# Extra bf16 matmuls ahead of and inside a sigmoid recurrence, and a preloaded activation table

### What does this kernel compute?

```python
# layer 0: x + windowed attention (3x3), then a top-2-of-8 expert layer, with residuals
# layer 1: a 27-tap convolution over channels, iterated 20 times, then this:
def _L1_ffn_ref(x, W, V, gamma, beta):
    Wx = jnp.einsum('bti,hi->bth', x, W)
    flat = Wx.reshape(B * T, H)
    ...
    Wx = ((flat - mean) * jax.lax.rsqrt(var + BN_EPS) * gamma + beta).reshape(B, T, H)
    Vt = V.T
    def step(yt, wx_t):
        yt = jax.nn.sigmoid(wx_t + yt @ Vt)
        return (yt, yt)
    y0 = jnp.zeros((B, H), dtype=Wx.dtype)          # B = 8 images, H = 128
    _, ys = jax.lax.scan(step, y0, jnp.swapaxes(Wx, 0, 1))
    return jnp.swapaxes(ys, 0, 1)
```

### What does the change do?

TensorE gets 24 matmuls (bf16, 128x128 weights, 512 columns) after the two that clear the scan's banks, and one more of them behind the four of each step. All write PSUM bank 7, which nothing reads in the scan, and wait for no semaphore. ScalarE's Sigmoid table is loaded by an explicit instruction ahead of its loop. That loop now holds all steps: the peeled first pair is gone, and in its place GpSimd clears the first half of the state buffer and raises `out_ready` by 2, so every count of that semaphore is 2 higher.

```diff
@@ -57,6 +57,7 @@
 QBLK = 32
 QUARTERS = BLK // QBLK
 PAIR = 2 * QBLK
+WARM = 24
 
 
 def program(nc, x_halo, valid, w_qkvT, w_projT, b_proj, ln1_g, ln1_b, ln2_g, ln2_b, router_w, router_b,
@@ -271,15 +272,15 @@
                 sp.dma_start(out.rearrange("b c t -> c b t")[:, :, bass.ds(at, BLK)], outb)\
                     .then_inc(S["out_stored"], 16)
             load_wx(0, 0, False)
-            load_res(0, 0, False)
+            load_res(2, 0, False)
             if n_blocks > 1:
                 with sp.Fori(0, n_blocks - 1) as n:
                     at = sp.snap(n * BLK)
                     quarters = sp.snap(n * QUARTERS + QUARTERS)
                     load_wx(quarters, at, True)
-                    load_res(quarters, at, True)
+                    load_res(sp.snap(n * QUARTERS + QUARTERS + 2), at, True)
                     store(at)
-            sp.wait_ge(S["out_ready"], QUARTERS * n_blocks)
+            sp.wait_ge(S["out_ready"], QUARTERS * n_blocks + 2)
             store((n_blocks - 1) * BLK)
             sp.wait_ge(S["out_stored"], 16 * n_blocks)
 
@@ -324,26 +325,33 @@
                         m = pe.matmul(psZ[32 * g:32 * g + 32, h, IMGS * j:IMGS * (j + 1)], v_rec[:, 32 * g:32 * g + 32],
                                       prev, start=False, stop=True, skip_group_check=True)
                     m.then_inc(S["step_mm"], 1)
+
+                    busy()
+
+            def busy():
+
+                pe.matmul(ps[:, 7, :], ident_b[:], spread[:, 0:4, :], start=True, stop=True, skip_group_check=True)
+            for _ in range(WARM):
+                busy()
             with steps_loop(pe, 0, n_blocks * BLK // PAIR) as n:
                 steps(n, 0)
                 steps(n, 1)
 
         def scan_act(ac):
-            def steps(n, h, first):
-                if not first:
-                    ac.wait_ge(S["out_ready"], 2 * n + h - 1)
+            def steps(n, h):
+                ac.wait_ge(S["out_ready"], 2 * n + h + 1)
                 for j in range(QBLK):
                     ac.wait_ge(S["step_mm"], (2 * n + h) * QBLK + j + 1)
                     ac.activation(y[:, h, j, :], psZ[:, h, IMGS * j:IMGS * (j + 1)], ACT.Sigmoid).then_inc(S["y_ready"], 1)
-            steps(0, 0, True)
-            steps(0, 1, True)
-            with steps_loop(ac, 1, n_blocks * BLK // PAIR) as n:
-                steps(n, 0, False)
-                steps(n, 1, False)
+            ac.preload_act_table(ACT.Sigmoid)
+            with steps_loop(ac, 0, n_blocks * BLK // PAIR) as n:
+                steps(n, 0)
+                steps(n, 1)
 
         def scan_pool(pl):
 
             pl.memset(scan_fill, 0.0).then_inc(S["fill_ready"], 1)
+            pl.memset(y[:, 0], 0.0).then_inc(S["out_ready"], 2)
             pl.memset(y[:, 1], 0.0).then_inc(S["y_ready"], 1)
 
             def add(n):
```

### Where does the old version spend its time?

The page is one execution under the profiler, slowest core; times in us unless marked ns, Lnnn a source line. Parts: engine busy times, 40 slices in busy tenths (PEclk is TensorE's granted clock), DMA queues, the critical chain, the costliest instruction groups (busy, mean ns, idle before and its releaser), DMA issues.

```text
span 8906.3 us, 159947 instructions
## 1 busy us (share of the span) xinstructions
PE 6574.7 (74%) x56757; PEld 3436.9 (39%) x56757; DVE 5249.8 (59%) x8044; ACT 2303.6 (26%) x6466; POOL 3670.7 (41%) x2668
## 2 busy tenths in 40 slices
PE   6888888888888888888888888888744444444444
PEld 2444444443444344434444444444333333333333
DVE  6878888888878878787888888887600000000000
ACT  1222222222222222222222222222122333233322
POOL 4555555555556555555555555555400000000000
PEclk8888888888888889888888888888855555555555
DMA  0000000000000000000000000000000000000000
GB/s 13 11 11 16 11 11 11 16 11 11 11 16 11 11 11 16 11 11 11 16 11 11 11 16 11 11 11 16 9 23 21 21 20 20 21 21 21 21 21 16
DMA packets 149312, 128.84 MB, mean 14 GB/s; under 512 B 16024, under 2 KB 116512, under 8 KB 149280
## 3 DMA queue, kind: packets, MB, share of 16 engines
q1 hardware_dynamic: 149280, 128.43, 4.7%
HBM read 78.07 MB, written 50.33 MB: 14 GB/s over the span
## 4 chain that ended last, share of the span: by engine, by line
PE 39%; issue 31%; DVE 22%; ACT 4%; DMA 2%; POOL 2%; DVEq 1%; SPq 0%; POOLq 0%; ACTq 0%
PE ps L539 7%; PE ps L747 5%; DVE prod_d L1062 5%; PE ps L626 4%; PE ps L784 4%; PE ps L816 3%; PE ps L703 2%; DMA out<-hs 2%; PE ps L597 1%; DVE win L1286 1%; DVE win L1275 1%; PE ps L746 1%; PE ps L687 1%; POOL hs L353 1%; PE ps L550 1%
## 5 line engine op out<-in xcount | busy, mean ns | idle before, releaser
L324 PE MATMUL ps<-hs,v_rec 128*32 128x8 f32 x32768 | 1212.0, 212 | 1225.5 <-ACT hs L337 1220.3
L290 DVE TENSOR_SCALAR ps<-hs,tiny 128x256 f32<-128x256 f32 x128 | 93.1, 728 | 2309.3 <-ACT hs L337 2303.1
L324 PEld LDWEIGHTS ps<-hs,v_rec 128*32 128x32 f32 x32768 | 824.6, 140 | 1613.6 <-ACT hs L337 1607.6
L486 POOL TENSOR_TENSOR prod_p<-q,k_pad 128x512 f32<-128x512 f32 x768 | 1224.7, 1623 | 520.4 <-PE ps L626 511.8
L337 ACT ACTIVATE hs<-ps 128x8 f32<-128x8 f32 x4096 | 729.6, 178 | 1711.4 <-PE ps L324 1708.8
L353 POOL TENSOR_TENSOR hs<-hs 128x256 f32<-128x256 f32 x128 | 108.8, 850 | 2331.7 <-ACT hs L337 2331.7
L1275 DVE TENSOR_TENSOR ev<-ps,v_pad 128x512 f32<-128x512 f32 x1280 | 839.0, 685 | 220.9 <-PE ps L703 220.9
L703 PE MATMUL ps<-eT,spread 120*128 120x512 bf16 x1600 | 610.8, 435 | 375.4 <-DVE win L1275 361.6
L474 POOL TENSOR_TENSOR rs<-var,minus_half 128x4 f32<-128x4 f32 (+1 forms) x256 | 324.3, 1267 | 1362.4 <-DVE var L1033 1324.3
L784 PE MATMUL ps<-win,wproj 128*128 128x512 f32 x1152 | 703.1, 695 | 202.8 <-DVE win L1286 200.1
L1062 DVE TENSOR_TENSOR prod_d<-q,k_pad 128x512 f32<-128x512 f32 x832 | 778.0, 965 | 5.9 <-ACT q L877 5.9
(11 more groups left out here) (206 smaller groups left out, 11174.7 us busy)
## 6 DMA issues: line engine op xcount, KB each, us to landing
xh<-x_halo SPq DMA_DIRECT2D x64, 384.0 KB, 3.2
xres<-x_halo SPq DMA_DIRECT2D x64, 256.0 KB, 3.4
xb_scratch<-xb SPq DMA_DIRECT2D x64, 256.0 KB, 3.5
wx_scratch<-wx SPq DMA_DIRECT2D x64, 256.0 KB, 2.0
hs<-wx_scratch SPq DMA_DIRECT2D x32, 512.0 KB, 3.9
hs<-xb_scratch SPq DMA_DIRECT2D x32, 512.0 KB, 4.1
out<-hs SPq DMA_DIRECT2D x32, 512.0 KB, 4.9
ok<-valid SPq DMA_DIRECT2D x64, 20.0 KB, 1.7
```

The lines of the kernel that those rows point to most:

```text
L324: m = pe.matmul(psZ[32 * g:32 * g + 32, h, IMGS * j:IMGS * (j + 1)], v_rec[:, 32 * g:32 * g + 32], prev, start=False, stop=True, skip_grou ...
L486: pl.tensor_tensor(rows(prod_p[:, n % POOL_RING, :]), rows(q[:]), head_shift(k_pad, SEQ[BY_POOL[n]]), ALU.mult).then_inc(S["prod_pool"], 1)
```

### How long did it take before?

| | |
|---|---|
| time, median of 3 runs | 8908.23 us (8902.82 to 8909.92) |
| profiled execution: time / span | 8908.03 us / 8906.3 us |
| mean granted TensorE clock over the span | 0.77 of full |
| busy over the span: TensorE / VectorE / ScalarE / GpSimd | 74% / 59% / 26% / 41% |
| first matmul of step 0 (timeline) | 6469.17 us |
| last Sigmoid starts (timeline) | 8901.57 us |

### What happened to the run time?

Faster: a run takes 2.1% less time than it did.

The changed kernel takes 8714.92 us (8710.78 to 8718.41, 4 runs) against 8905.90 us before (4 runs, one more than above): a ratio of 0.9785, 95% interval 0.9773 to 0.9797. That is 191 us less, where 530 us less were forecast, and the time lies above the range's upper end of 8520 us.

The account below looks back on a forecast made before the run. The scan was taken as one serial chain of TensorE, ScalarE and handovers, 0.59 us a step; 4096 times 0.13 us saved makes 530 us less, with the first step about 3 us later: 8380 us, between 8270 and 8520 us.

Parts of the forecast that it names:

- The clock will rise and stay: TensorE in the scan: four small matmuls and the extra one keep it busy, so the clock goes from 0.50 to 1.00.
- The clock shrinks the step's 0.30 us of matmuls to 0.16 to 0.18 us: TensorE's part of each scan step, scaled by 0.54; a step becomes 0.46 us, 530 us less over 4096 steps.
- The forecast's 0.54: Share of its low-clock time that an f32 matmul pair took at the high clock, 1.12 against 2.08 us; applied to the step.
- The extra matmul fits the gap: TensorE in each scan step: the filler, 0.22 us and its weight load, ends within a 0.29 us gap, little to spare.
- The milder miss: Scan steps: the filler holds up the next step by some 0.03 us, kernel at about 8500 us; no chance of its own.
- The forecast's 0.22 us: Full-clock time of one 512-column bf16 matmul behind another: two ended 0.60 us after the start, one alone takes 0.38 us.
- The 24 matmuls cost 3 us: Ahead of the scan, where TensorE idles 5.2 us: they take 7 to 9 us, first step about 3 us later.
- The preload of the table gives nothing: ScalarE ahead of the scan: it loads its table in idle time before and after the change, so no gain.
- The strongest way to the other side: Scan: clock stays 1.2 GHz, filler about 0.43 us plus load, step some 0.73 us, about 9480 us; slower given 0.07.

### Why the forecast of 530 us less came out as 191 us less

The main cause is that the four small matmuls of a step, on which the next step waits, hardly follow the clock. The change did raise TensorE's granted clock from 0.50 to 1.00 for the whole recurrence, but a step went from 0.593 to 0.545 us only, and steps at the high clock without the extra matmul took the same 0.545 us. Over 4096 steps that is 195 us, less about 4 us for a later start.

- **The clock will rise and stay: right, for half of the reason.** The forecast took the busier TensorE of a step with one more matmul to be enough, and named the 24 leading ones only for what they cost; that the change had them was luck as far as this reason goes. The windows show 1.00 throughout, but with the 24 leading matmuls taken away the clock stayed at 0.50 and the kernel took 9619 us, slower than before by 8%. With the matmul in the steps taken away the clock fell after five steps and the kernel took 8909 us, as before. The gain needs both parts.
- **The clock shrinks the step's 0.30 us of matmuls to 0.16 to 0.18 us: wrong, and this step failed.** The measured group went to 0.25 us, a factor of 0.83. The forecast's 0.54 came from an f32 matmul of 512 columns (2.08 us at the low clock, 1.12 us at the high one); the step's matmuls have 8 columns. What they cost is two passes, one after the other, and the way of the last result out to ScalarE.

The rows give the split. Durations of single passes in the scan (line, engine, count, shortest, median and longest in ns), before and then after:

```profile
L324 PE MATMUL ps<-hs,v_rec x13488: 201/210/223, 7000.0 to 8000.0; 128*32 128x8 f32 x199
```

```profile
L325 PE MATMUL ps<-hs,v_rec x14648: 176/184/197, 7000.3 to 8000.0; 128*32 128x8 f32 x198
```

A pass of eight columns takes 201 to 223 ns at the low clock and 176 to 197 ns at the high one: 25 ns less, not half. Matmul ends are modelled, so the split goes by starts. By the starts of single records in the two traces, medians over the steps after 7000 us, a step's last matmul starts 0.095 us after its first at the low clock and 0.073 at the high one, and ScalarE starts 0.268 and 0.242 us after that. So roughly half of the 0.05 us is the second pass starting earlier, and half a shorter way out. A step at the high clock is then 0.07 us to the last matmul's start, 0.24 us of way out, 0.18 us of activation and 0.05 us back, and the last two are the same at either clock.

The Trainium skill, "TensorE: Matmul & The Clock Gate", section "Single matmul latency", gives the latency of a lone bf16 matmul on the full array as (219 + N)/1.2 ns at the low clock and (398 + N)/2.4 ns at the high one, with a constant part only about 10% apart. By that page a matmul of N = 8 falls by an estimated 20 ns, from 189 to 169 ns; the traces agree in kind for the step's f32 passes, with 25 ns by the modelled ends and 26 ns (0.268 to 0.242 us) from the last matmul's start to ScalarE's.

- **The extra matmul fits the gap: right, with little room.** At the high clock, steps with nothing in front of them took the same 0.545 us, and a second 512-column matmul in each step added 0.172 us of its 0.22 us, so one leaves about 0.05 us. The milder miss that was named, a step held up by 0.03 us, is not what happened. The forecast's 0.22 us took 0.38 us for one matmul alone, which this line from before the scan shows:

```profile
6253.18 0.38 PE L703 MATMUL ps<-eT,spread 120*128 120x512 bf16 x1
```

- **The 24 matmuls cost 3 us: nearly.** Step 0 starts 5.17 us after VectorE begins the first quarters, where it was 0.84 us before: 4.3 us.
- **The preload of the table gives nothing: right as far as shown.** Before as after, the trace has one table load of 1.28 us, right behind ScalarE's last work of the first part (6459.50 us before, 6463.27 us after), and ScalarE is then idle for 8.75 and 10.52 us. The preload was not run alone, but with it, the new loop and the 24 matmuls and no matmul in the steps, the kernel took 8909 us against 8910 us before on the same chip.
- **The strongest way to the other side, a clock that stays low, at 9480 us:** it did not happen, but it was one constant away. Without the 24 it did, at 0.77 us a step instead of the 0.73 us estimated.

What decides whether the clock rises or stays is open. In the low state with 512 columns, in the high state with 512 and in the low state with 256, the profile's windows have TensorE busy for 89%, 91% and 100% of the time, and only the middle one keeps 1.00. Even these differences are not real: in the first two, 17% of the extra matmuls lack their record (in 1000 us, 1081 for 1305 weight loads, and 1516 for 1830), and all but about 1 us of the idle time stands where one is missing. With modelled ends, all three are busy throughout. The busy share, on which the forecast leaned, does not tell which state the loop takes.

### What carries over to other kernels?

Scale a chain by the clock only after asking what its matmuls are made of: the pair of 512 columns took 0.54 of its time at twice the clock, an eight-column pass 0.88. In such a chain passes and latency are the cost: one bf16 pass in place of two f32 ones, which leaves out the lower halves of the operands, was worth 299 us where doubling the clock gave 191 us. Work that is put in to hold a clock had to find the high state here, and it must fit the gap at the clock that it will really run at: the same matmul made this kernel 2% faster behind a burst of 24 and 8% slower without it. Test such a change in both parts, and read the granted clock by windows.

### What did the runs show of the hardware that was not expected?

- The recurrence has two lasting states with the same instructions in each step. Entered at 1.00 the clock held for 2.2 ms; entered at 0.50 it stayed there for 3.1 ms. By the profile TensorE had no idle time to speak of in either, where all its records are there.
- A matmul of 256 columns in each step did not hold the clock of 1.00 (it was lost after some ten steps), one of 512 did.
- The second pass of the four f32 matmuls starts 0.052 us after the first at the high clock and 0.075 us after it at the low one, although the four matmuls of a pass start within 0.02 us of each other. With one bf16 pass instead, a step was 0.073 us shorter.
